# A two-layer state-space and mixture-of-experts kernel: the first scan's last unit by token tiles, and three later weight loads

### What does this kernel compute?

```python
def step(state, inp):
    d, b, c, u = inp
    dA = jnp.exp(d[..., None] * A)
    state = state * dA + (d * u)[..., None] * b[:, None, :]
    return state, jnp.einsum('bdn,bn->bd', state, c)
...
y = (ys + D * u) * silu(z)
...
x = x + tanh(g_xattn[0]) * L0_xattn(ctx, layernorm(x))
x = x + tanh(g_ffn[0])   * L0_ffn(layernorm(x))      # 14 experts, top 2, and a shared one
x = x + tanh(g_xattn[1]) * L1_xattn(ctx, layernorm(x))
x = x + tanh(g_ffn[1])   * L1_ffn(layernorm(x))      # 16 experts, top 2, and a shared one
```

### What was edited?

The last unit's scan is cut into token tiles instead of channel halves, four scans for each tile, all its weighting is VectorE's, and the two states are no longer added ahead of the sum. Tile 0's weighted states go to the place of unit 4. Tile 1 is summed in another bank, into which the sum so far is copied by way of the same place. The gate and the turn go tile by tile; tile 1's gate stands behind tile 0's statistics. The second-to-last unit is weighted and summed by token tiles too. Five idle products behind the turn are gone. GpSimd's softplus step stands between the two inverse deviations. The raw weight pieces 6, 7 and 8 of the second FFN are issued ahead of the weights of steps 16, 18 and 20 instead of ahead of the store of the router's weights.

```diff
+SPARE_UNIT = LAST_UNIT - 3
...
+RAW_NEXT_AT = {16: (6,), 18: (7,), 20: (8,)}
...
@@ order @@
-        o.append(("ccopy", g))
+        if g < LAST_UNIT:
+            o.append(("ccopy", g))
...
+        if g == LAST_UNIT - 1:
+            o.append(("sum", g - 2))
...
-        if g >= 2:
+        if g >= 2 and g != LAST_UNIT - 1:
             o.append(("sum", g - 2))
-    o.extend([("sum", NQ - 2), ("late", 0), ("sum", NQ - 1)])
-    o.extend([("gate", 0), ("rest", 1), ("turn_y", 0), ("renorm", 0), ("turn_x", 0), ("x_parts", 0)])
+    o.extend([("sum_tile", (NQ - 2, 0)), ("sum_tile", (NQ - 1, 0)), ("late", 0), ("sum_tile", (NQ - 2, 1)), ("turn_gated", 0),
+              ("sum_early", 1), ("sum_tile", (NQ - 1, 1)), ("turn_gated", 1), ("renorm", 0), ("turn_x", 0), ("x_parts", 0)])
...
@@ build @@
+        def sums(t):
+            if t:
+                return ps_b[:, 0:L].rearrange("p (h l) -> p h l", h=NH)
+            return ps_out[0][:].rearrange("p (h l) -> p h l", h=NH)[:, :, 0:P]
...
+            if g == SPARE_UNIT:
+                return summed, NQ
...
@@ sync @@
-            for j in range(EARLY_PLACES, NP[1]):
-                raw(1, j)
...
+                for j in RAW_NEXT_AT.get(i, ()):
+                    raw(1, j)
...
@@ gpsimd @@
-                        whole = slice(0, NH)
-                        parts = {LAST_UNIT - 1: (slice(0, 1), slice(1, NH)), LAST_UNIT: (slice(0, 1),)}.get(arg, (whole,))
-                        for part in parts:
+                        tiles = tuple(slice(t * P, (t + 1) * P) for t in range(NH))
+                        for part in {LAST_UNIT - 1: tiles, LAST_UNIT: ()}.get(arg, (slice(0, L),)):
                             cmul(pool, nc.gpsimd, arg, part).then_inc(weighted_by_pool, 1)
...
-                elif what == "rest":
-                    pool.wait_ge(gated_done, NH)
-                    softplus_rest(pool, nc.gpsimd, arg)
...
+                        if arg == 0 and t == 0:
+                            pool.wait_ge(normed_done, 1)
+                            softplus_rest(pool, nc.gpsimd, 1)
...
@@ scalar @@
+                    act.wait_ge(gated_done, 1)
+                    copy(early_sums, ps_out[0][:].rearrange("p (h l) -> p h l", h=NH)[:, :, P:L]).then_inc(early_copied, 1)
...
@@ tensor @@
+            def add_tile(g, t):
                 if g == LAST_UNIT:
-                    for n, h in enumerate(reversed(range(NH))):
-                        pe.wait_ge(pair_added, n + 1)
-                        mm = pe.matmul(ps_out[0][:, h * L:(h + 1) * L], ident, unit(g)[:, h, 0], start=False,
-                                       stop=(h == 0))
-                elif g == LAST_UNIT - 1:
-                    for h in range(NH):
-                        pe.wait_ge(weighted_by_pool, g + 1 + h)
-                        for i in range(2):
-                            mm = pe.matmul(ps_out[0][:, h * L:(h + 1) * L], ident, unit(g)[:, h, i], start=False,
-                                           stop=False)
+                    pe.wait_ge(weighted_by_vector, t + 1)
                 else:
-                    wait_weighted(pe, g)
-                    for i in range(2):
-                        mm = pe.matmul(ps_out[0][:], ident, unit(g)[:, :, i], start=False, stop=False)
-                mm.then_inc(summed, 1)
+                    pe.wait_ge(weighted_by_pool, g + 1 + t)
+                toks = slice(t * P, (t + 1) * P)
+                source = unit(SPARE_UNIT if g == LAST_UNIT and t == 0 else g)
+                for i in range(2):
+                    mm = pe.matmul(sums(t), ident, source[:, :, i, toks], start=(t == 1 and g < LAST_UNIT and i == 0),
+                                   stop=(g == LAST_UNIT and i == 1))
+                if t:
+                    mm.then_inc(summed, 1)
+                elif g == LAST_UNIT:
+                    mm.then_inc(tile_summed, 1)
+            def add_early():
+                pe.wait_ge(early_copied, 1)
+                pe.matmul(sums(1), ident, early_sums, start=False, stop=False)
 
...
-                    keep_warm(ps_b if arg else ps_gu[0], 10 if arg else 5)
...
@@ vector @@
+            def z_first(t):
                 dve.wait_ge(z_normed_s, 1)
                 dve.wait_ge(z_tanh, 1)
-                nc.vector.scalar_tensor_tensor(out=flat(z_silu[:]), in0=flat(z_silu[:]), scalar=1.0,
-                                               in1=flat(z_normed[:]), op0=ALU.add, op1=ALU.mult).then_inc(z_silu_done, 1)
+                toks = slice(t * P, (t + 1) * P)
+                nc.vector.scalar_tensor_tensor(out=z_silu[:, :, toks], in0=z_silu[:, :, toks], scalar=1.0,
+                                               in1=z_normed[:, :, toks], op0=ALU.add, op1=ALU.mult).then_inc(z_silu_done, 1)
+            def gate_first(t):
+                dve.wait_ge(gate_ready, 1)
+                dve.wait_ge(z_silu_done, t + 1)
+                if t:
+                    dve.wait_ge(summed, NQ)
+                else:
+                    dve.wait_ge(tile_summed, 1)
+                toks = slice(t * P, (t + 1) * P)
+                nc.vector.scalar_tensor_tensor(out=gated[:, :, toks], in0=sums(t), scalar=gate_f[:, 0:1],
+                                               in1=z_silu[:, :, toks], op0=ALU.mult, op1=ALU.mult).then_inc(gated_done, 1)
+            def add_gated(y, t):
+                dve.wait_ge(y_psum, NH * y + t + 1)
+                nc.vector.tensor_tensor(running(y, t), running(y, t), turn_bank(t)[:, 0:D], ALU.add).then_inc(x_gated, 1)
+                dve.wait_ge(x_gated, NH * y + t + 1)
+                stats(X_NORM[y] + t, running(y, t))
+            def late():
                 dve.wait_ge(row_s, 16)
                 dve.wait_ge(const_s, 16)
-                dve.wait_ge(gate_ready, 1)
+                add_gated(0, 0)
+                moments(X_NORM[0])
+                z_first(1)
+                gate_first(1)
+                softplus_start(1)
+                normalise(X_NORM[0], normed[:, 0], running(0, 0)).then_inc(normed_done, 1)
+                add_gated(0, 1)
+                moments(X_NORM[0] + 1)
+                normalise(X_NORM[0] + 1, normed[:, 1], running(0, 1)).then_inc(normed_done, 1)
+                a_negate(1)
+                split_b(1, 0)
+                split_b(1, 1)
 
...
+            def last_unit():
+                s = state[:, LAST_UNIT % STATES].rearrange("p (c l) -> p c l", c=2 * NH)
+                a = ps_decay[LAST_UNIT % 2][:].rearrange("p (c l) -> p c l", c=2 * NH)
+                c = c_bank(LAST_UNIT).rearrange("p (i l) -> p i l", i=2).unsqueeze(1)
+                def weigh(t, to):
+                    toks = slice(t * P, (t + 1) * P)
+                    nc.vector.tensor_tensor(to[:, :, :, toks], unit(LAST_UNIT)[:, :, :, toks],
+                                            c[:, :, :, toks].broadcast_to([P, NH, 2, P]), ALU.mult).then_inc(weighted_by_vector, 1)
+                def scan(t, done):
+                    for n in range(2 * NH):
+                        part = slice(t * P, (t + 1) * P)
+                        before = s[:, n, P - 1:P] if t else 0.0
+                        ins = nc.vector.tensor_tensor_scan(s[:, n, part], a[:, n, part], s[:, n, part], before, ALU.mult,
+                                                           ALU.add)
+                    ins.then_inc(done, 1)
+                scan(0, scan_half)
+                dve.wait_ge(scan_half, 1)
+                dve.wait_ge(crep_psum, NQ)
+                dve.wait_ge(summed, SPARE_UNIT + 1)
+                weigh(0, unit(SPARE_UNIT))
+                scan(1, scan_done)
+                z_first(0)
+                gate_first(0)
+                dve.wait_ge(scan_done, NQ)
+                weigh(1, unit(LAST_UNIT))
...
```

More of the change, by code:

```diff
@@ L459, in build @@
         summed = sem("summed")
-        pair_added = sem("pair_added")
+        tile_summed = sem("tile_summed")
+        early_copied = sem("early_copied")
         acc_done = sem("acc_done")
@@ L617, in pool_weighted @@
         def pool_weighted(g):
-            return g + 1 if g < LAST_UNIT - 1 else g + 2
+            return g + 1 if g < LAST_UNIT - 1 else LAST_UNIT + 1 if g <= LAST_UNIT else g + 1
         def wait_weighted(eng, g):
@@ L624, in wait_weighted @@
             if g == LAST_UNIT:
-                eng.wait_ge(weighted_by_vector, 1)
+                eng.wait_ge(weighted_by_vector, NH)
         def state_read(g):
+            if g == SPARE_UNIT:
+                return summed, NQ
             return (summed, g + 1) if g < NQ else (acc_done, g - NQ + 1)
@@ L660, in unit, with cmul @@
             return state[:, g % STATES].rearrange("p (h i l) -> p h i l", h=NH, i=2)
-        def cmul(eng, ops, g, halves):
-            c = c_now[:, g % 2].rearrange("p (i l) -> p i l", i=2).unsqueeze(1)
+        early_sums = unit(SPARE_UNIT)[:, :, 0, P:L]
+        def cmul(eng, ops, g, toks):
+            c = c_now[:, g % 2].rearrange("p (i l) -> p i l", i=2)[:, :, toks].unsqueeze(1)
```

(89 more changed lines are left out.)

### What does the profiler show before the change?

The page is one execution under the profiler, slowest core; times in us unless marked ns, Lnnn a source line. Parts: engine busy times, 40 slices in busy tenths (PEclk is TensorE's granted clock), DMA queues, the critical chain, the costliest instruction groups (busy, mean ns, idle before and its releaser), DMA issues.

```text
span 147.6 us, 2255 instructions; the slowest of 8 cores (146.0 to 147.6 us)
## 1 busy us (share of the span) xinstructions
PE 126.9 (86%) x623; PEld 93.1 (63%) x623; DVE 122.2 (83%) x276; ACT 82.3 (56%) x179; POOL 92.4 (63%) x86
## 2 busy tenths in 40 slices
PE   6775557976698589997999999999999978999992
PEld 1343333322244289784888888889998436888892
DVE  0597999999999878999999999999938862867752
ACT  3258999999794031434746565564624413785440
POOL 4003197999985410001699999999997810199950
PEclk9999555699999999999999999999999999999999
DMA  4879999999534799925799662322022000000001
GB/s 120 166 229 348 326 314 222 315 326 356 185 62 87 195 341 290 357 94 72 147 112 176 204 182 65 115 80 71 0 75 71 0 0 2 0 0 4 0 0 36
DMA packets 11404, 21.21 MB, mean 144 GB/s; under 512 B 1760, under 2 KB 5632, under 8 KB 11392
## 3 DMA queue, kind: packets, MB, share of 16 engines
q1 hardware_dynamic: 11248, 20.94, 51.1%
q10 hardware_dynamic: 144, 0.13, 0.3%
HBM read 20.91 MB, written 0.16 MB: 143 GB/s over the span
## 4 chain that ended last, share of the span: by engine, by line
PE 54%; DVE 21%; DMA 8%; POOL 7%; issue 5%; ACT 2%; SPq 1%; DVEq 0%; POOLq 0%; ACTq 0%
PE ps_gu L1205 20%; PE ps_out L1246 9%; PE ps_gu L1220 7%; DVE state L1659 6%; PE ps_out L1262 4%; DMA ctx_t<-ctx_in 4%; POOL state L672 3%; DVE state L1646 3%; DMA z_normed<-cw_far 2%; POOL wide_hl L769 2%; DMA cw_far<-cw_t 2%; PE ps_b L1220 2%; PE ps_b L1089 2%; PE ps_b L1105 1%; PE ps_out L1127 1%
## 5 line engine op out<-in xcount | busy, mean ns | idle before, releaser
L1205 PE MATMUL ps_gu<-xn_next,wide_raw 128*128 128x256 f32 (+1 forms) x224 | 41.9, 335 | 0.5 <-ACT xn_next L862 0.5
L1205 PEld LDWEIGHTS ps_gu<-xn_next,wide_raw 128*128 128x128 f32 x224 | 35.7, 191 | 4.1 <-ACT xn_next L862 0.7
L1042 ACT ACTIVATE th<-ps_gu 128x256 f32<-128x256 f32 x29 | 11.1, 384 | 27.0 <-PE ps_gu L1205 22.2
L1246 PE MATMUL ps_out<-down_w,hid 128*128 128x256 f32 x88 | 22.0, 380 | 1.1 <-POOL hid L776 1.1
L769 POOL TENSOR_TENSOR wide_hl<-wide_raw,wide_hl 128x1024 fp32r<-128x1024 f32 x9 | 21.4, 2375 | 0.8 <-DVE acc_sum L1448 0.8
L1671 DVE TENSOR_TENSOR_SCAN state<-ps_x,state 128x512 f32<-128x512 f32 x16 | 19.6, 1223 | 0.5
L672 POOL TENSOR_TENSOR state<-state,c_now 128x1024 f32<-128x1024 f32 (+1 forms) x9 | 17.8, 2000 | 1.4 <-DVE state L1659 1.4
L1246 PEld LDWEIGHTS ps_out<-down_w,hid 128*128 128x128 f32 x88 | 15.8, 190 | 3.2 <-issue 1.5
L950 ACT ACTIVATE ps_x<-delta,a_neg 128x255 f32<-128x255 f32 x32 | 13.9, 467 | 4.9 <-DVE state L1671 4.3
L1659 DVE TENSOR_TENSOR_SCAN state<-ps_decay,state 128x1024 f32<-128x1024 f32 x7 | 16.0, 2279 | 0.0
L786 POOL TENSOR_TENSOR down_lo<-down_w,down_hi 128x512 fp32r<-128x512 f32 x9 | 11.4, 1296 | 6.9 <-DVE cw L1606 6.9
(11 more groups left out here) (207 smaller groups left out, 237.1 us busy)
## 6 DMA issues: line engine op xcount, KB each, us to landing
wide_raw<-wide_in SPq DMA_DIRECT2D x20, 512.0 KB, 12.0
down_w<-down_in SPq DMA_DIRECT2D x20, 256.0 KB, 12.5
pack<-pack_in SPq DMA_DIRECT2D x2, 273.0 KB, 7.3
c_more<-c_far SPq DMA_DIRECT2D x1, 512.0 KB, 5.5
c_now<-c_far SPq DMA_DIRECT2D x1, 512.0 KB, 6.4
conv_w<-conv_in SPq DMA_DIRECT2D x2, 133.0 KB, 3.9
x<-x_in SPq DMA_DIRECT2D x1, 256.0 KB, 4.3
z_normed<-cw_far SPq DMA_DIRECT2D x2, 128.0 KB, 5.8
```

What stands on the lines that cost most here:

```text
L1205: mm = pe.matmul(gu_bank(arg)[:, out_cols], wide_raw[:, j, 1, first:first + P], xn_next[:, d, tokens], start=(d == 0), stop=(d == NH - 1))
L1246: mm = pe.matmul(ps_out[tile][:, 0:D], hid[:, arg % HID_PLACES, at:at + P], down_w[:, j, blk * D:(blk + 1) * D], start=(j == blk == 0), st ...
```

### How fast was the old version?

| what | value |
|---|---|
| time, median of 3 | 149.28 us (149.11 to 149.44) |
| the profiled execution | 149.45 us, span 147.6 us (cores 146.0 to 147.6) |
| PE busy | 126.9 us (86%) |
| DVE busy | 122.2 us (83%) |
| POOL busy | 92.4 us (63%) |
| ACT busy | 82.3 us (56%) |
| chain that ended last | PE 54%, DVE 21%, DMA 8%, POOL 7%, issue 5% |

### What happened to the run time?

The kernel now needs 0.56% less time.

| | before | after |
|---|---|---|
| median of 23 executions, us | 149.58 | 148.59 |
| ratio, 95% interval | | 0.9944 (0.9924 to 0.9964) |
| the profiled execution, us | 149.45 | 151.08 |
| its cores' spans, us | 146.0 to 147.6 | 145.1 to 149.3 |

By the ratio the change made the kernel 0.56% faster, 0.8 us. The medians above count all 23 executions, while the ratio leaves out the disturbed ones and, of the kernel after, 4 more in which one core ended 1.7 to 3.5 us behind the next at a lower granted clock (150.07 to 151.86 us, the profiled one among them). Counted in, the mean is 148.9 us beside 149.3 to 149.5 before (without or with one execution of 152.11 us), and the gain is 0.3 to 0.4%.

A forecast was written before the change was run, and what follows sets the result against it. Bound: a chain of waits through VectorE, TensorE's short sums and turns, and the norm, then TensorE up to 110 us. 149.28 less 0.6 and 0.7, with 0.1 given back, made 148.1 us, range 147.2 to 149.4.

The forecast's parts named there:

- The tiles: From the last unit's scan to the first FFN: tile 0 gated 2 us sooner, second norm's turn about 52.9; 0.6 us gained.
- The loads: At the router weights' store: three raw loads moved away, store near 2.2 us instead of 3.00, 0.7 us of TensorE's idle time gone.
- 0.1 given back: Behind the router weights' wait: GpSimd and VectorE nearly full, so 0.1 us of the gain is lost again.
- the strongest way to slower: First FFN step without idle products: clock falls to 1.2 GHz, some 6 us of products at half rate, 152 us; slower in all 0.15.

### Why was the prediction nearly right, and where it missed?

**The main cause.** The measured gain, 149.58 to 148.59 us (ratio 0.9944), is mainly the first FFN's earlier start: from the start of the scan of the last unit (the first scan's last two states) to the store of the router's weights it is 19.15 us instead of 19.84, the same on every core that keeps its clock, and from there to the end nothing of it is lost: from the scan to the end such cores take 103.5 to 103.8 us instead of 104.2 to 104.4 on the five that had not waited for the router's weights, and 105.0 to 105.4 on the three that had. The moved loads make it possible to keep that gain: with the tile work alone the kernel took 150.95 us, 1.2% more than before, and 151.58 with idle products (matmuls whose result nothing reads) that held the clock up to 60 us, since TensorE then waits up to 3.1 us for the router's weights. Falls of TensorE's granted clock, from 1.00 to 0.50, give a part back on some cores.

**The tiles, 0.6 us forecast.** The first token tile was to be gated 2 us sooner, the FFN to begin 1.2 us sooner and then to wait for the second tile's norm, and 0.6 us to be left. Measured from the scan's start they are 1.8, 1.3 and, at the store, 0.7 us. The four scans of the second tile took 1.60 us instead of the 1.3 assumed. That the first tile's gain is mostly lost at the second one's norm was read rightly: VectorE does one tile's work behind the other's, and the norm comes only 0.3 us sooner. The rest is that its turn now follows at once, 0.05 us behind the norm's end (52.12 and 52.07) and not 0.51 (53.51 and 53.00) as before.

**The loads, 0.7 us forecast.** With three raw loads moved away, the store of the router's weights was to take 2.2 us instead of 3.00, and 0.7 of TensorE's 1.08 us of idle time for them to go. The store takes 1.46, and all of the idle time goes. The transfers were to be free from about 58 us; on core 7 they are 0.53 busy at 58 to 59 and still (0.01) at 60 to 61, just ahead of the store at 60.85. But the forecast read one core. Before, only three cores of eight waited there (0.42, 0.50 and 1.08 us), so for the kernel before the term is worth between nothing and 1.1 us, by which core ends last. With the loads moved alone no core waited, and the time could not be told from before's in two executions. And the term was worked out against the old kernel alone, not against the tile work without it. The tile work lets the same queue begin the loads 1.2 us later and issue the store 0.7 us sooner; with the old place of the loads it made TensorE wait up to 2.0 us, and up to 3.1 with the clock held up. The two parts of the change don't add: the loads' move is worth most when the tiles are there, 2.3 us between the medians (150.95 and 148.6) and 3.5 with the idle products in both kernels (151.58 and 148.04). The Trainium skill's page "DMA: Bandwidth & Descriptors", in "Queues, rings and completion order", says that each DMA engine takes turns between queue rows by packets; here the profile has 11,248 of 11,404 packets in one queue, q1, the store's and the loads' among them, so the store can't pass the loads in that way. Whether another row would have let it pass was not tried.

**The sum, 148.1 us, with 0.1 given back.** Here a step failed. The forecast gave back 0.1 us for full engines and nothing for the fall of the granted clock, which it named only as the strongest way to slower, at 152 us. It is neither all nor nothing: the fall comes on some cores. Core 3 of the kernel after in the profiled execution, in windows (granted clock in the third column from the end):

```profile
51.00:52.00 1.00, 0.53 (x4) 0.29 (x4) 0.88 (x6) 0.38 (x1) 1.00 (x1) 1.00 1.01 188
52.00:53.00 1.00, 0.93 (x8) 0.74 (x7) 0.24 (x2) 0.00 (x0) 0.66 (x2) 0.90 1.03 201
53.00:54.00 1.00, 0.76 (x4) 0.77 (x5) 0.93 (x4) 0.04 (x1) 0.00 (x0) 0.50 0.76 229
...
58.00:59.00 1.00, 1.00 (x6) 1.00 (x6) 0.88 (x5) 0.00 (x0) 0.00 (x0) 0.50 1.01 410
59.00:60.00 1.00, 1.00 (x9) 1.00 (x7) 0.20 (x1) 0.00 (x0) 0.00 (x0) 0.69 0.98 401
60.00:62.00 2.00, 2.00 (x12) 1.79 (x11) 1.21 (x6) 0.50 (x2) 0.00 (x0) 1.00 0.23 92
```

TensorE is busy half of the time from 51 to 52 us; then its products start in earnest, and from late in 52 to 53 until within 59 to 60 they run at 0.50 of the clock. That is 1.2 GHz instead of 2.4. By the Trainium skill's page "TensorE: Matmul & The Clock Gate", in "What's actually happening", the clock has these two states, and "the default state is throttled, and activity releases the throttle"; the traces agree on the two states, as every window without a change in it has 0.50 or 1.00, and this fall came behind a thin stretch and ended after TensorE had been busy throughout 54 to 59 us. A long fall cost this core 3.0 us at the store (22.14 less 19.15), a short one on core 5 1.06 us; two cores of eight had a fall here and three when the kernel was run again (148.62 us). The forecast's 152 us doesn't follow from its own words either, as 6 us at half rate cost 3 us, which gives 151.1 from 148.1; the executions with a long fall took 150.07 to 151.86 us. That the idle products held the fall off before is shown: with the kernel before altered in nothing but that its five idle products were left out, it took 152.43 us (ratio 1.023) with a fall on all eight cores. With six such products in the new kernel's gaps no core fell, and it took 148.04 us; none of its 12 executions took over 149.50 us, while 6 of 33 of the whole change took over 150, each with a core of low granted clock. So the falls are put down to the thin stretch without products; for the new kernel this rests on one trace and these 12 executions. Since that kernel and the whole change had the same ratio (0.9943 and 0.9942, the former with a wide interval), it stays open how much of the 0.5 us between forecast and result the clock explains. How busy TensorE is from 48 to 52 us doesn't tell the cases apart by itself: it was 2.2 to 2.4 us of 4 before, with no fall, and 2.1 to 2.5 after, with a fall on two cores. Only the ends are clear: 3.4 to 3.5 us with the six products, and no fall; 1.3 to 1.5 in the kernel before without its five, and a fall everywhere.

**Luck in the number.** The core that the forecast read had waited 1.08 us before and took 105.4 us from the scan to the end. Without a fall the cores now take 103.5 to 103.8, which is 1.6 to 1.9 us less and more than the 1.2 us forecast. The five cores that had not waited gained 0.4 to 0.9, some cores now have a fall, and the kernel's time fell by 0.8. So the forecast was too low for the core that it read and too high for the kernel, and that it came within 0.5 us is partly luck.

### What carries over to other kernels?

When a stage is moved forward, work out for each transfer queue what moves with it: here the tile work brought a small store 1.9 us closer to 4 MB of loads on the same queue, and alone it made the kernel slower. Work behind two tiles on one engine gains what the second tile gains, not the first. Idle products were worth their place here where TensorE's other work was thin (leaving five out cost 2.3%, and six put where it waited anyway did not delay the store, 19.15 to 19.18 us from the scan). Look at the granted clock of every core, since a fall may strike two of eight, and not only at the median: 4 of 23 executions here took over 150 us for that reason.

### What did the runs show of the hardware?

From the issue of a 16 KB store to the next issue, which waits for it, it took 1.42 to 1.46 us with the transfers still, on every core of the kernels with the loads moved, 1.7 to 3.2 with the end of the raw loads beside it, and 2.8 to 4.7 (tiles alone) or 2.4 to 5.6 (with products) when these loads lay 1.9 us closer. A fall of TensorE's granted clock came in different lengths for the same code on cores of one execution: up to the store it cost 1.06 and 3.0 us in the kernel after, and 1.6, 2.4 and 4.5 us in the kernel before without its five products. Behind the wait for the router's weights, with the tiles, the products and the loads in their old place, it came on two cores that had waited 1.98 and 2.78 us, and not on three that had waited 1.65, 1.93 and 3.12, so the length of one wait doesn't decide it.
